# Routing logits of the first four groups computed apart from their values, which move to the end of the first phase; five routing batches in place of four

## The chip, the cores and the metric

The kernel runs on one core of one Trainium2 chip. The metric is device time of one execution in microseconds (us), lower is better. Engines are called PE (TensorE), DVE (VectorE), ACT (ScalarE), POOL (GpSimd) and SP (SyncE, which only issues transfers here).

## The reference, cut to what matters

```python
x  = L0_attn_x                      # (1, 4096, 256) float32
xn = (x - mean) / sqrt(var + 1e-5)
q, k, v = xn@Wq.T + bq, xn@Wk.T + bk, xn@Wv.T + bv
qk    = q @ k.T                     # 4096 x 4096
theta = 0.5 + 0.2*sigmoid(qk) + 0.15*tanh(qk) + 0.1*relu(qk)
s     = (softmax(theta) @ v) @ Wo.T + bo
gates = softmax(xn @ gate_w.T + gate_b)        # 8 experts
top_gates, top_idx = top_k(gates, 2)
f     = sum over the 2 picks of top_gates * (xn @ expert_w[e].T + expert_b[e])
out   = x + s * silu(f)
```

## The kernel before, in words

All 4096 tokens are held as 32 tiles of 128; two tiles make a group, so there are 16 groups (`NG`). Matrices are split into a high and a low part (`_hi`, `_lo`, float32r) and a product is three passes: hi*hi, hi*lo, lo*hi. Every engine's program is written out by hand, in order; engines wait for each other on counting semaphores.

**First phase.** x arrives in three transfers of 4, 12 and 16 tiles (`x_part`). For each tile DVE takes statistics (`bn_stats`); once per part a chain of some twenty small instructions (`layer_norm_terms`) makes `rstd` and `shift`: on DVE for part 0, on POOL for parts 1 and 2. Then group by group: ACT normalises in place (`normalise`, line 204), PE transposes into PSUM (`xn_transposes`, line 195), ACT copies the high part (`xn_high`, line 210), DVE subtracts to get the low part (`xn_low`, line 214), SP stores both. `values(f)` (line 442) multiplies group f by `vg`, 264 columns wide: 256 of the folded value and output weights and 8 of the gate, so one product gives the values and the routing logits. ACT copies values and logits out of PSUM (`split_v`, lines 506 and 507), DVE makes the low part of the values (line 557).

A loop over steps f holds the order: at step f each engine handles transposes of group f+2, normalising of group f+3 and values of group f; from step 16 on the step is `keys(f - 16)` (line 455), 12 matmuls that multiply the transposed x by `a` = Wk^T Wq.

**Routing.** Groups are routed in batches (`BATCHES`, of 2, 3, 5 and 6 groups; `BEND` holds their ends). For a batch DVE picks the two best experts (`pick_first`, `pick_second`, 12 small instructions, lines 589 to 611, ending in `both_done`); PE counts rows per expert (`ranks`, lines 466 to 469, after 6 filler matmuls of `busy`, line 188); DVE turns counts into addresses (`slots`, ends at line 624); POOL scatters the rows of x to DRAM, two indirect transfers per tile (line 429), 64 in all. POOL also folds `wq` and `wk` between batch 0 and batch 1 (line 277).

**Second phase.** Seven chunks of scores (`EARLY`, line 726) are computed ahead of the main attention loop, the last two with the expert units between them: `UNITS = (0, 0, 0, 0, 0, 20, 19)`. Five chunks run alone; after the sixth the units begin. PE then runs `busy(..., 16)`, 32 pieces, and transposes unit 0. SP loads unit rows (line 761) only after every scatter has landed (`scattered`) and the table of units is ready. The units' results are stored by ACT's queue (`expert_out_scratch`, line 832). After them comes the main attention loop, from about 230 us to the end.

Of the kernel before, what the change touches and what calls it, by code (L numbers as in the profile page):

```python
# [17 lines left out]
E = 8  # L18
# [12 lines left out]
BATCHES = (2, 3, 5, 6)  # L31
# [8 lines left out]
XROWS = E * REGION + SPARE * UR  # L40
XPARTS = (4, 12, 16)
# [47 lines left out]
def build(nc, x, wq, wk, wv, wo_t, small, gate_0, expert_rows, expert_0, bo, out):  # L89
# [6 lines left out]
    with ctx:  # L96
# [38 lines left out]
        x_all = sb("x_all", [P, NT, D], F32, phase12, "right")  # L135
        a_hi = sb("a_hi", [P, KD, D], F32R, phase12, "right")
# [40 lines left out]
        stats_done, qk_folded = sem("stats_done"), sem("qk_folded")  # L177
# [68 lines left out]

        with nc.Block() as block:

            with ExitStack() as ph:
# [13 lines left out]
                ps_b = ps("ps_b", [P, KD, D], ph)  # L263
# [28 lines left out]

                @block.gpsimd
                def _(pool):
# [10 lines left out]

                    layer_norm_terms(pool, nc.gpsimd, Steps(pool, ln_steps[1]), 1)

                @block.tensor
                def _(pe):
                    pe.wait_ge(pool_const, 6)  # L310
# [5 lines left out]
                    for h in range(KD):  # L316
                        for k in range(KD):
                            mm = nc.tensor.matmul(ps_b[:, h, :], wv_f[:, k, h * P:(h + 1) * P], wo_sb[:, k, :],
                                                  start=h > 0 and k == 0, stop=k == KD - 1)
                        if h == 0:  # L320
                            pe.wait_ge(pool_const, 6)
                            xn_transposes(pe, 0)
                    mm.then_inc(v_product, 1)

                @block.scalar
                def _(act):
# [3 lines left out]
                    normalise(act, 0)  # L330
                    xn_high(act, 0)
                    normalise(act, 1)
                    act.wait_ge(v_product, 1)
                    nc.scalar.copy(vg_hi[:, :, 0:D], ps_b[:]).then_inc(v_high, 1)

                @block.vector
                def _(dve):
# [14 lines left out]
                    def fold_values():  # L352
                        dve.wait_ge(v_in, 16)
                        dve.wait_ge(small_in, 16)
                        less_first(nc.vector, wv_f, wv_sb, 2).then_inc(v_folded, 1)

                    layer_norm_terms(dve, nc.vector, Steps(dve, ln_steps[0]), 0, beside=fold_values)
# [4 lines left out]
                    dve.wait_ge(w_steps, 1)  # L362
                    nc.vector.tensor_copy(vg_hi[:, :, D:], gw_f[:]).then_inc(w_steps, 1)
                    dve.wait_ge(w_steps, 2)
                    nc.vector.tensor_tensor(vg_lo[:, :, D:], gw_f[:], vg_hi[:, :, D:].bitcast(F32), ALU.subtract)
                    statistics(dve, range(XEND[0], XEND[1]))
                    xn_low(dve, 0)
                    dve.wait_ge(v_high, 1)
                    nc.vector.tensor_tensor(vg_lo[:, :, 0:D], ps_b[:], vg_hi[:, :, 0:D].bitcast(F32), ALU.subtract
                                            ).then_inc(v_low, 1)  # L370
# [4 lines left out]
            ps_v = ps("ps_v", [P, 2, GT, BANK], phase12)  # L375
# [5 lines left out]
            ENDS_STEP = NG + 3  # L381
# [31 lines left out]
            def _(pool):  # L413
                layer_norm_terms(pool, nc.gpsimd, Steps(pool, ln_steps[2]), 2)
                for b, end in enumerate(BEND):
                    if b == 1:
                        pool.wait_ge(small_in, 16)
                        pool.wait_ge(qk_in, 32)
                        less_first(nc.gpsimd, wq_f, wq_sb, 0)
                        less_first(nc.gpsimd, wk_f, wk_sb, 1).then_inc(qk_folded, 1)  # L420
                        pool.wait_ge(qk_folded, 1)
# [11 lines left out]
            def _(pe):  # L433
                def values(f):
                    pe.wait_ge(xt_lo, f + 1)
                    after(pe, v_lo, f - 1)
                    for t in range(GT):
                        n = 0
                        for k in range(KD):
                            hi, lo = (group(a, f)[:, k, t * P:(t + 1) * P] for a in (k_hi, k_lo))  # L440
                            for left, right in passes(hi, lo, vg_hi[:, k, :], vg_lo[:, k, :]):
                                mm = nc.tensor.matmul(ps_v[:, f % 2, t, 0:VG], left, right, start=n == 0, stop=n == 3 * KD - 1)  # L442
                                n += 1
# [27 lines left out]

                xn_transposes(pe, 1)
                busy(ps_a[:, 0, 0:P], 6)
                pe.wait_ge(v_low, 1)
                values(0)
                values(1)
                xn_transposes(pe, 2)
                xn_transposes(pe, 3)
                ranks(0)
                for f in range(2, 2 * NG):  # L480
                    if f + 2 < NG:
                        xn_transposes(pe, f + 2)
                    if f == A_STEP:
                        pe.wait_ge(qk_folded, 1)
# [5 lines left out]
                    if f - 1 in BEND[1:]:  # L490
                        ranks(BEND.index(f - 1))
                    if f < NG:
                        values(f)
                    else:
                        if f == NG:
                            pe.wait_ge(a_low, 1)
                        keys(f - NG)
# [5 lines left out]
            def _(act):  # L503
                def split_v(f):
                    act.wait_ge(vg_ready, f + 1)
                    nc.scalar.copy(vals[:, f * GT:(f + 1) * GT, 0:D], ps_v[:, f % 2, :, 0:D])
                    nc.scalar.copy(logits[:, f * GT:(f + 1) * GT, :], ps_v[:, f % 2, :, D:VG]).then_inc(v_hi, 1)
# [16 lines left out]
                xn_high(act, 1)  # L524
                split_v(0)
                normalise(act, 2)
                split_v(1)
                xn_high(act, 2)
                normalise(act, 3)
                xn_high(act, 3)  # L530
                normalise(act, 4)
                for f in range(2, 2 * NG):
                    if f + 2 < NG:
                        xn_high(act, f + 2)
                    if f + 3 < NG:
                        normalise(act, f + 3)
                    if f == 10:
                        act.wait_ge(qk_folded, 1)
# [3 lines left out]
                    if f < NG:  # L542
                        split_v(f)
                    else:
                        split_k(f - NG)
                    if f - NG - 2 in range(len(EW_PARTS)):
                        expert_high(f - NG - 2)
                    if f - 2 in BEND:
                        gate_exp(BEND.index(f - 2))

            @block.vector
            def _(dve):
                gate = Steps(dve, gate_steps)

                def split_v(f):
                    dve.wait_ge(v_hi, f + 1)
                    nc.vector.tensor_tensor(vals[:, f * GT:(f + 1) * GT, VW:VW + D], ps_v[:, f % 2, :, 0:D],
                                            vals[:, f * GT:(f + 1) * GT, 0:D].bitcast(F32), ALU.subtract
                                            ).then_inc(v_lo, 1)
# [701 lines left out]
```

## Time and profile before

| | |
|---|---|
| median of 3 executions | 976.13 us (972.63 to 978.5) |
| profiled execution, its own time | 972.68 us |
| its span | 970.5 us |
| TensorE clock over the span | 0.991 of full |
| PE busy | 923.4 us (95%) |
| DVE, ACT, POOL busy | 670.5, 627.8, 714.3 us |

The span is the time between the first and the last instruction in the trace; the profiled execution's own time is 2.2 us more. Times in the trace count from the start of the span.

### The profile page before, as it was taken

To read this page: it belongs to the slowest core of one execution; us is meant where nothing else is said; L and a number is where in the kernel's file an instruction comes from. 1 tells how busy PE (TensorE), PEld (TensorE's weight loads), DVE (VectorE), ACT (ScalarE), POOL (GpSimd) and SP (SyncE) were. 2 spreads that over 40 slices of the span, in tenths; PEclk is the share of its full clock that TensorE was granted. 3 is DMA by queue.
4 is the path that set the end of the run, shared out by engine and by line. 5 is a ranking of instruction groups with operands and counts; after the bars stand their busy time and mean duration, and the time that the engine had idled before them with its cause. 6 is when DMAs were issued, how large, how long until landed. Compare 5 with 4: busy or idle time off the path is not lost.

```text
span 970.5 us, 18978 instructions
## 1 busy us (share of the span) xinstructions
PE 923.4 (95%) x7556; PEld 910.6 (94%) x7556; DVE 670.5 (69%) x866; ACT 627.8 (65%) x777; POOL 714.3 (74%) x430
## 2 busy tenths in 40 slices
PE   5898979998899999999999999999999999999977
PEld 5888878988899999999999999999999999999977
DVE  7668664425777777777777777776767776767775
ACT  2664335544776767777767767677767676777654
POOL 2776720001899989989898989898989898999831
PEclk9899999999999999999999999999999999999999
DMA  9876447673011110101010101010101011110101
GB/s 309 274 249 205 153 138 246 213 235 109 11 34 34 33 52 16 61 6 61 13 54 23 50 22 45 23 45 28 39 28 39 31 36 34 34 34 12 39 17 44
DMA packets 53864, 75.94 MB, mean 78 GB/s; under 512 B 6034, under 2 KB 35219, under 8 KB 53395
## 3 DMA queue, kind: packets, MB, share of 16 engines
q1 hardware_dynamic: 41728, 47.72, 16.0%
q0 software_dynamic: 6144, 16.79, 5.5%
q10 hardware_dynamic: 5906, 10.24, 2.8%
q8 instruction: 60, 0.98, 0.4%
q14 instruction: 26, 0.20, 0.1%
HBM read 39.60 MB, written 35.13 MB: 77 GB/s over the span
## 4 chain that ended last, share of the span: by engine, by line
PE 78%; DVE 6%; ACT 6%; DMA 6%; issue 3%; POOL 1%; ACTq 0%; SPq 0%; DVEq 0%
PE ps_s L726 36%; PE ps_o L1028 12%; PE ps_o L1029 11%; PE ps_o L1030 11%; DMA expert_out_scratch<-y_sb 4%; PE ps_y L794 1%; PE ps_v L455 1%; ACT y_sb L828 1%; DMA x_all<-in_x 1%; ACT x_all L204 1%; DVE ring L748 1%; PE ps_v L442 1%; DVE p_lo L1157 1%; PE ps_x L195 1%; ACT th L733 1%
## 5 line engine op out<-in xcount | busy, mean ns | idle before, releaser
L1209 POOL TENSOR_TENSOR ring<-ring,top_z 128x1024 f32<-128x1024 f32 x120 | 289.6, 2414 | 110.0 <-ACT top_z L1077 109.0
L1215 POOL TENSOR_TENSOR p_lo<-ring,p_hi 128x1024 fp32r<-128x1024 f32 x118 | 285.0, 2415 | 53.2 <-ACT p_hi L1101 53.2
L726 PE MATMUL ps_s<-xq_hi,k_hi 128*128 128x256 f32 x1008 | 287.3, 285 | 10.6 <-DVE ring L753 8.8
L726 PE MATMUL ps_s<-xq_lo,k_hi 128*128 128x256 f32 x1008 | 285.6, 283 | 0.0
L726 PE MATMUL ps_s<-xq_hi,k_lo 128*128 128x256 f32 x1008 | 285.5, 283 | 0.0
L1028 PE MATMUL ps_o<-vals,p_hi 128*128 128x258 f32 x960 | 273.6, 285 | 3.0 <-DVE p_lo L1157 3.0
L1029 PE MATMUL ps_o<-vals,p_hi 128*128 128x256 f32 x960 | 271.5, 283 | 0.0
L1030 PE MATMUL ps_o<-vals,p_lo 128*128 128x258 f32 x960 | 271.1, 282 | 0.0
L753 DVE SCALAR_TENSOR_TENSOR ring<-ps_s,ring 128x1024 f32<-128x1024 f32 x126 | 153.8, 1221 | 124.5 <-ACT ps_s L737 124.5
L726 PEld LDWEIGHTS ps_s<-xq_hi,k_hi 128*128 128x128 f32 x1008 | 193.1, 192 | 12.0 <-DVE ring L753 9.8
L1101 ACT CAST p_hi<-ring 128x1024 fp32r<-128x1024 f32 x128 | 134.5, 1051 | 107.0 <-PE ps_o L1030 104.0
L726 PEld LDWEIGHTS ps_s<-xq_hi,k_lo 128*128 128x128 f32 x1008 | 193.6, 192 | 0.0
L726 PEld LDWEIGHTS ps_s<-xq_lo,k_hi 128*128 128x128 f32 x1008 | 193.3, 192 | 0.0
L733 ACT ACTIVATE th<-ps_s 128x1024 f32<-128x1024 f32 x126 | 129.6, 1028 | 98.2 <-PE ps_s L726 96.7
L1028 PEld LDWEIGHTS ps_o<-vals,p_hi 128*128 128x128 f32 x960 | 182.3, 190 | 3.4 <-DVE p_lo L1157 3.4
L745 DVE SCALAR_TENSOR_TENSOR zmax<-ps_s,zmax 128x1024 f32<-128x1024 f32 x110 | 134.7, 1224 | 69.7 <-ACT th L733 69.6
L1030 PEld LDWEIGHTS ps_o<-vals,p_lo 128*128 128x128 f32 x960 | 182.7, 190 | 0.0
L1029 PEld LDWEIGHTS ps_o<-vals,p_hi 128*128 128x128 f32 x960 | 182.5, 190 | 0.0
L748 DVE SCALAR_TENSOR_TENSOR ring<-ps_s,th 128x1024 f32<-128x1024 f32 x126 | 152.9, 1214 | 0.0
L1096 ACT ACTIVATE ring<-ring 128x1024 f32<-128x1024 f32 x128 | 134.5, 1051 | 2.1 <-DVE ring L1150 2.0
L737 ACT ACTIVATE ps_s<-ps_s 128x1024 f32<-128x1024 f32 x126 | 126.8, 1006 | 8.5 <-DVE ring L748 8.4
L429 POOL DMA_INDIRECT expert_rows_scratch<-x_all,slot x64 | 66.1, 1033 | 27.3 <-issue 24.7
(212 smaller groups left out, 1163.1 us busy)
## 6 DMA issues: line engine op xcount, KB each, us to landing
xr<-expert_rows_scratch SPq DMA_DIRECT2D x39, 256.0 KB, 3.4
expert_out_scratch<-y_sb ACTq DMA_DIRECT2D x39, 256.0 KB, 3.3
xn_t_scratch<-k_hi SPq DMA_DIRECT2D x16, 256.0 KB, 2.9
xn_t_scratch<-k_lo SPq DMA_DIRECT2D x16, 256.0 KB, 3.7
xq_hi<-xn_t_scratch SPq DMA_DIRECT2D x16, 256.0 KB, 2.6
xq_lo<-xn_t_scratch SPq DMA_DIRECT2D x16, 256.0 KB, 2.9
x_in<-in_x SPq DMA_DIRECT2D x32, 128.0 KB, 2.0
out_y<-x_in SPq DMA_DIRECT2D x32, 128.0 KB, 1.9
```

The lines of the kernel that those rows point to most:

```text
L726: mm = nc.tensor.matmul(chunk_ps(s)[:, kt, :], left, right, start=n == 0, stop=n == 3 * KD - 1)
L733: nc.scalar.activation(th[:], chunk_ps(s), ACT.Tanh, scale=0.5).then_inc(th_done, 1)
L745: nc.vector.scalar_tensor_tensor(zmax[:], chunk_ps(s), 0.0, zmax[:], ALU.max, ALU.max).then_inc(c_done, 1)
L748: nc.vector.scalar_tensor_tensor(ring[s % RING][:], chunk_ps(s), 0.0, th[:], ALU.max, ALU.add).then_inc(a_done, 1)
L753: nc.vector.scalar_tensor_tensor(er[:], chunk_ps(s), 1.5, er[:], ALU.mult, ALU.add).then_inc(b_done, 1)
L1028: nc.tensor.matmul(o[:, 0:VW], hi, v[:, 0:VW], start=begin, stop=False, skip_group_check=True)
L1029: nc.tensor.matmul(o[:, 0:D], hi, v[:, VW:VW + D], start=False, stop=False, skip_group_check=True)
L1030: mm = nc.tensor.matmul(o[:, 0:VW], lo, v[:, 0:VW], start=False, stop=end, skip_group_check=True)
L1096: nc.scalar.activation(er[:], er[:], ACT.Exp, scale=0.1).then_inc(exp_done, 1)
L1101: nc.scalar.copy(p_hi[:, e % PBUF], er[:]).then_inc(p_hi_done, 1)
L1209: nc.gpsimd.tensor_tensor(ring[d % RING][:], ring[d % RING][:], top_z[:, d // CPB % 2].broadcast_to([P, KPC, GW]), ALU.subtract).then_inc( ...
L1215: nc.gpsimd.tensor_tensor(p_lo[:, e % PBUF], ring[e % RING][:], p_hi[:, e % PBUF].bitcast(F32), ALU.subtract).then_inc(p_lo_done, 1)
```

## The change

The weights of the gate also go into a tile of their own, `gw_both` (8 high columns, then 8 low ones). For the first four groups (`AHEAD = BEND[1]` = 4) the logits come from `gate_logits(f)`: per tile two matmuls of 16 columns and two of 8. DVE adds the two halves out of PSUM (`sum_logits`). The values of those four groups are computed after those of groups 4 to 15 (`ORDER`), so the loop's step f now handles values number f-4 and the keys begin at step 20; the loop runs over f = 4 to 35. Batches are (2, 2, 3, 4, 5) groups; the last three are ranked at steps 8, 12 and 17. The fold of `wv` moves from DVE to POOL, that of `wq` and `wk` from POOL to ACT. POOL computes the layer-norm terms of part 2 only after it has scattered batch 0. Statistics on DVE are interleaved with the low parts. x's third part is loaded after `wq` and `wk`. In the second phase two fillers of 8 matmuls (ahead of chunks 3 and 4) are dropped. `UNITS` is as it was.

```diff
-BATCHES = (2, 3, 5, 6)
+BATCHES = (2, 2, 3, 4, 5)
+AHEAD = BEND[1]
...
+        def gate_logits(pe, f):
+            pe.wait_ge(gw_split, 1)
+            pe.wait_ge(xt_lo, f + 1)
+            after(pe, logits_done, f - 1)
+            for t in range(GT):
+                tokens = slice(f * GW + t * P, f * GW + (t + 1) * P)
+                both_sums = ps_g(f)[:, t].rearrange("p h e -> p (h e)")
+                for k in range(KD):
+                    nc.tensor.matmul(both_sums, k_hi[:, k, tokens], gw_both[:, k, :], start=k == 0, stop=False,
+                                     skip_group_check=True)
+                for k in range(KD):
+                    mm = nc.tensor.matmul(both_sums[:, 0:E], k_lo[:, k, tokens], gw_both[:, k, 0:E], start=False,
+                                          stop=k == KD - 1, skip_group_check=True)
+            mm.then_inc(logits_ready, 1)
...
                     load_x(sp, 1)
-                    load_x(sp, 2)
                     sp.dma_start(wq_sb[:], rows(wq)).then_inc(qk_in, 16)
                     sp.dma_start(wk_sb[:], rows(wk)).then_inc(qk_in, 16)
+                    load_x(sp, 2)
...
+                    less_first(nc.gpsimd, wv_f, wv_sb, 2).then_inc(v_folded, 1)
                     layer_norm_terms(pool, nc.gpsimd, Steps(pool, ln_steps[1]), 1)
...
+                    product(0)
+                    pe.wait_ge(pool_const, 6)
+                    xn_transposes(pe, 0)
+                    xn_transposes(pe, 1)
+                    gate_logits(pe, 0)
+                    gate_logits(pe, 1)
+                    product(1).then_inc(v_product, 1)
...
+                    statistics(dve, range(XEND[0], XEND[0] + 2))
                     xn_low(dve, 0)
+                    statistics(dve, range(XEND[0] + 2, XEND[0] + 6))
+                    xn_low(dve, 1)
+                    statistics(dve, range(XEND[0] + 6, XEND[1]))
...
+            ORDER = list(range(AHEAD, NG)) + list(range(AHEAD))
+            RANKS = {BEND[b] + 1: b for b in range(2, len(BATCHES))}
+            ENDS_STEP = NG + 6
...
-                layer_norm_terms(pool, nc.gpsimd, Steps(pool, ln_steps[2]), 2)
                 for b, end in enumerate(BEND):
                     if b == 1:
-                        less_first(nc.gpsimd, wq_f, wq_sb, 0)
-                        less_first(nc.gpsimd, wk_f, wk_sb, 1).then_inc(qk_folded, 1)
+                        layer_norm_terms(pool, nc.gpsimd, Steps(pool, ln_steps[2]), 2)
...
-                xn_transposes(pe, 1)
-                busy(ps_a[:, 0, 0:P], 6)
-                pe.wait_ge(v_low, 1)
-                values(0)
-                values(1)
+                ranks(0)
                 xn_transposes(pe, 2)
                 xn_transposes(pe, 3)
-                ranks(0)
-                for f in range(2, 2 * NG):
+                gate_logits(pe, 2)
+                gate_logits(pe, 3)
+                xn_transposes(pe, AHEAD)
+                pe.wait_ge(v_low, 1)
+                pe.wait_ge(logits_done, AHEAD)
+                ranks(1)
+                xn_transposes(pe, AHEAD + 1)
+                for f in range(AHEAD, NG + AHEAD + NG):
                     if f + 2 < NG:
                         xn_transposes(pe, f + 2)
+                    if f in RANKS:
+                        ranks(RANKS[f])
...
-                    if f < NG:
-                        values(f)
+                    if f - AHEAD < NG:
+                        values(f - AHEAD)
                     else:
-                        keys(f - NG)
+                        keys(f - AHEAD - NG)
...
                 for s in range(EARLY):
-                    if s in (3, 4):
-                        busy(ps_t[:, 0, 0, 0:P], 8)
```

DVE's order in the first phase is now: statistics of part 1 (12 tiles) with `xn_low(0)` and `xn_low(1)` between them, `sum_logits` 0 and 1, both picks of batch 0, low part of `vg`, two statistics, `slots(0)`, ten statistics, `xn_low(2)`, two statistics, `xn_low(3)`, `sum_logits(2)`, two statistics, `sum_logits(3)`, both picks of batch 1, `xn_low(4)`, `slots(1)`, `xn_low(5)`, and then the loop. In the loop the four parts of the expert weights are subtracted (`expert_diff`) at steps 19, 21, 22, 23 and their low parts (`expert_low`) made at steps 24 to 27; before, these were steps 17 to 20 and 20 to 23, where the keys began at 16.

## Rows read from the trace of the kernel before

**Rows 1.** The page: shares of the chain that ended last, by engine.
```profile
PE 78%; DVE 6%; ACT 6%; DMA 6%; issue 3%; POOL 1%; ACTq 0%; SPq 0%; DVEq 0%
```

**Rows 2.** Busy time by stretch: from:to, length, then each engine's; PEclk is TensorE's clock.
```profile
79.20:102.70 23.50, 22.46 (x182) 21.54 (x181) 20.30 (x36) 12.01 (x20) 15.92 (x13) 1.00 0.59 178
102.70:134.80 32.10, 26.58 (x210) 26.21 (x211) 22.12 (x31) 10.36 (x11) 18.93 (x20) 0.95 0.34 112
...
24.20:30.40 6.20, 4.54 (x20) 4.14 (x21) 4.07 (x17) 3.61 (x8) 4.18 (x20) 0.50 0.95 352
```

**Rows 3.** ACT's timeline: start, length, line; the copies of values 4, 5, 6, 10, 11 and 15.
```profile
38.46 0.57 ACT L506 CAST vals<-ps_v 128x512 fp32r<-128x512 f32 x1
...
40.78 0.57 ACT L506 CAST vals<-ps_v 128x512 fp32r<-128x512 f32 x1
...
46.80 0.59 ACT L506 CAST vals<-ps_v 128x512 fp32r<-128x512 f32 x1 [3.60 <-PE ps_v L442]
...
55.84 0.59 ACT L506 CAST vals<-ps_v 128x512 fp32r<-128x512 f32 x1
...
63.63 0.59 ACT L506 CAST vals<-ps_v 128x512 fp32r<-128x512 f32 x1 [5.42 <-PE ps_v L442]
...
71.24 0.59 ACT L506 CAST vals<-ps_v 128x512 fp32r<-128x512 f32 x1 [1.14 <-PE ps_v L442]
```

**Rows 4.** The chain that ended last, 12 to 105 us: start, length, what.
```profile
12.68 4.02 DVE stats L221 x12
...
45.23 1.54 PE ps_v L442 x12
56.59 1.73 PE ps_a L487 x8
58.32 1.34 PE ps_r L188 x12
59.84 2.01 PE ps_r L468 x18
...
79.17 1.46 PE ps_v L455 x12
...
95.00 1.65 PE ps_v L455 x12
96.73 5.92 PE ps_v L455 x48
102.65 1.45 issue
```

**Rows 5.** Groups of instructions up to 102.7 us: shapes, count, busy us, mean ns.
```profile
L214 DVE TENSOR_TENSOR k_lo<-ps_x,k_hi 128x512 fp32r<-128x512 f32 x16 | 10.9, 684 | 0.5
...
L577 DVE TENSOR_TENSOR ew_lo<-ew,ew_hi 128x1024 fp32r<-128x1024 f32 x4 | 4.8, 1206 | 0.0
```

**Rows 6.** POOL's timeline: layer-norm terms of part 2, scatters 1, 8 and 64, and a slow one.
```profile
24.94 0.24 POOL L228 TENSOR_TENSOR total<-stats 128x16 f32<-128x16 f32 x1 [1.94 <-DVE stats L221]
...
31.18 0.25 POOL L245 TENSOR_SCALAR shift<-newton 128x16 f32<-128x16 f32 x1
33.03 1.22 POOL L429 DMA_INDIRECT expert_rows_scratch<-x_all,slot  x1 [1.60 <-DVE slot L624]
...
42.16 0.96 POOL L429 DMA_INDIRECT expert_rows_scratch<-x_all,slot  x1 [0.30 <-issue]
...
88.86 2.62 POOL L429 DMA_INDIRECT expert_rows_scratch<-x_all,slot  x1 [0.30 <-issue]
...
128.25 0.96 POOL L429 DMA_INDIRECT expert_rows_scratch<-x_all,slot  x1 [0.30 <-issue]
```

**Rows 7.** PE's timeline at the start of the units: the filler and the transposes.
```profile
131.03 3.74 PE L188 MATMUL ps_t<-ident 128*128 128x128 f32 x32
...
135.81 0.66 PE L782 MATMUL ps_t<-ident,xr 128*128 128x128 f32 x4 [0.60 <-DMA xr<-expert_rows_scratch]
```

**Rows 8.** The page's transfers: count, KB each, median us from issue to landing.
```profile
expert_out_scratch<-y_sb ACTq DMA_DIRECT2D x39, 256.0 KB, 3.3
```

More of the change, by code:

```diff
@@ L309, in _, with product @@
                 def _(pe):
+                    def product(h):
+                        for k in range(KD):
+                            mm = nc.tensor.matmul(ps_b[:, h, :], wv_f[:, k, h * P:(h + 1) * P], wo_sb[:, k, :],
+                                                  start=h > 0 and k == 0, stop=k == KD - 1)
+                        return mm
                     pe.wait_ge(pool_const, 6)
@@ L350, in _ @@
                     statistics(dve, range(XEND[0]))
[L352 to L357, printed above, removed]
+                    layer_norm_terms(dve, nc.vector, Steps(dve, ln_steps[0]), 0)
+                    dve.wait_ge(small_in, 16)
                     dve.wait_ge(gate_in, 16)
@@ L440, in values @@
                             hi, lo = (group(a, f)[:, k, t * P:(t + 1) * P] for a in (k_hi, k_lo))
-                            for left, right in passes(hi, lo, vg_hi[:, k, :], vg_lo[:, k, :]):
-                                mm = nc.tensor.matmul(ps_v[:, f % 2, t, 0:VG], left, right, start=n == 0, stop=n == 3 * KD - 1)
+                            for left, right in passes(hi, lo, vg_hi[:, k, 0:width], vg_lo[:, k, 0:width]):
+                                mm = nc.tensor.matmul(ps_v[:, i % 2, t, 0:width], left, right, start=n == 0, stop=n == 3 * KD - 1)
                                 n += 1
@@ L503, in _, with split_v @@
             def _(act):
[L504 to L507, printed above, removed]
+                def split_v(i):
+                    f = ORDER[i]
+                    tiles = slice(f * GT, (f + 1) * GT)
+                    act.wait_ge(vg_ready, i + 1)
+                    if f >= AHEAD:
+                        nc.scalar.copy(logits[:, tiles, :], ps_v[:, i % 2, :, D:VG])
+                    nc.scalar.copy(vals[:, tiles, 0:D], ps_v[:, i % 2, :, 0:D]).then_inc(v_hi, 1)
                 def split_k(g):
@@ L649, in _ @@
+                statistics(dve, range(XEND[1], XEND[1] + 2))
+                slots(0)
+                logit_diffs(0)
+                statistics(dve, range(XEND[1] + 2, XEND[1] + 12))
                 xn_low(dve, 2)
-                slots(0)
+                statistics(dve, range(XEND[1] + 12, XEND[1] + 14))
                 xn_low(dve, 3)
-                logit_diffs(0)
-                for f in range(2, 2 * NG):
+                sum_logits(2)
+                statistics(dve, range(XEND[1] + 14, XEND[2]))
@@ L654, in _ @@
+                sum_logits(3)
+                pick_first(1)
+                pick_second(1)
+                xn_low(dve, AHEAD)
+                slots(1)
+                xn_low(dve, AHEAD + 1)
+                gate_weights(0)
+                logit_diffs(1)
+                for f in range(AHEAD, NG + AHEAD + NG):
                     if f + 2 < NG:
                         xn_low(dve, f + 2)
-                    if f in BEND[1:]:
+                    if f in BEND[2:]:
                         pick_first(BEND.index(f))
@@ L667, in _ @@
+                    if f in RANKS:
+                        logit_diffs(RANKS[f])
                     if f == A_STEP + 1:
```

149 lines of the change are left out of this document (80 added, 69 removed).

## The prediction

> **What bounds the kernel now.** I read the page first: the chain that ended last is 78% PE [rows 1], most of it in the main loop after 230 us, which the change does not touch. So the question is when that loop is reached, and I went through the first 135 us with the busy times by stretch, then the chain, then each engine's timeline.
>
> Three regimes follow one another. Up to 31 us PE mostly waits; its clock is at the lower level, 1.2 GHz, from 24.2 to 30.4 us, after it had waited for group 2 [rows 2]. From 38 us the copies of values come 2.32 us apart (38.46 to 40.78) when nothing disturbs them [rows 3]: that is ACT's work for one group (high part, normalising, values, logits) with one short wait for the transposes. Each routing batch tears a hole in this: values 6 come 6.02 us after values 5 [rows 3]. From 79.17 us PE multiplies keys without a hole, in 23.5 us with 22.46 busy [rows 2, 4]. Then a chain of scores and DVE work of fixed length, 32.1 us, leads to the units; DVE is busy for 22.1 of them [rows 2].
>
> Beside all this POOL scatters rows from 33.03 to 129.2 us [rows 6]. PE runs its filler from 131.03 to 134.77 and does not wait for the first unit's rows; it waits 0.60 us for the second's [rows 7]. So scatter and PE arrive almost together, with PE's side setting the end.
>
> **The change part by part.** I work against the profiled execution (972.68 us, span 970.5), and carry the difference to the median of 976.13.
>
> *The start, up to step 5: +1.9.* The statistics of part 1 (12.68 to 16.70) get two low parts between them, 0.6 each beyond overlap, so they end near 17.95 [rows 4, 5]. POOL needs 6.5 us for a set of layer-norm terms (24.94 to 31.43) [rows 6]: part 1's are ready near 24.5, some 1.3 later than now, less what the shorter part saves. POOL then scatters eight times, 1.30 us apart (33.03 to 42.16 is seven) [rows 6], to 34.9, and only then does part 2's terms, to 41.4. Group 8 is normalised in step 5, just before that step's copy, which took place at 40.78 [rows 3]; with 1.0 us of normalising after 41.4 the copy comes no sooner than 42.4: +1.6. By PE's path (groups 2 and 3 transposed and their logits taken at the low clock, batch 1 picked and ranked before group 5's transposes) I get about +1.9, an estimate. Ends: +1.6, and +4 if all 32 logit matmuls and the fillers run at the low clock. I take +1.9. The fold of `wv` on POOL lies in POOL's idle time ahead of 16.7 us; the fold of `wq` and `wk` on ACT and the first product lie between 18 and 24 us, where ACT waits for POOL's terms. If that cover were gone, it would cost ACT four passes, about 2 us.
>
> The logit matmuls have no row of their own shape. The nearest small ones are those of the ranks, 18 pieces in 2.01 us, 0.11 each [rows 4]; from below they cost nothing, since the two groups' 16 lie in PE's idle time. The Trainium skill ("TensorE: Matmul & The Clock Gate", Back-to-back issue gap) gives a sustained 81 ns for a pair of weight load and 128-column matmul; by that the pair of groups would take 1.3 us where 0.11 each gives 1.8, a start 0.5 us sooner. The trace's pieces, slower than that, have the say.
>
> *Steps 5 to 15: -0.45.* Batch 2 is three groups, as batch 1 was, ranked with the same lag behind its last logits: the same hole, 3.4 us after 0.3 is caught up, at step 8 instead of 6 [rows 3]. From step 10 on the product of `wk` and `wq` (1.73), a filler (1.34) and the ranks follow one another on PE, as they did between 55.84 and 63.63 [rows 3, 4]; batch 3 has 8 tiles instead of 10, four pieces at 0.11 less. The copies of steps 5 to 15 take what they took. So step 15's copy, at 71.24 now, falls at 71.24 + 1.9 - 0.45 = 72.7.
>
> *The tail of the values: +5.95 - 0.65.* Now it is 7.93 us from that copy to the second key at 79.17, with one key inside and the last batch, 12 tiles, picked and ranked [rows 3, 4]. Afterwards one value stands in place of the key, and the batch has 10 tiles: 0.45 less ranking, about 0.2 less picking. Then three more values (1.5 each) [rows 4], and sixteen keys where fifteen were left. In all four more products on PE, at 1.49: 5.95. This is the core of it: values 0 to 3 were made where PE was idle or waited on ACT, and now stand in a row on the engine that sets the end.
>
> *The keys: -1.7.* Fifteen keys took 23.5 us; undisturbed ones come 1.45 us apart (four in 5.92, less the tail of the last), disturbed ones 1.73 (95.00 to 96.73) [rows 4]. The disturbance is DVE's expert work: eight pieces of 1.2 beside a low part of 0.68 per key [rows 5]. Now one piece falls before the keys, routing is over, and PE may run three keys ahead, so DVE catches up in time: 1.7 us come back. Ends: 0 and -1.7.
>
> *Fixed chain and units: -0.6.* The two fillers dropped ahead of chunks 3 and 4 take 0 to +1.2: chunk 3 may run at the low clock, but ACT's next pass on it waits for DVE, busy with the unit table, some 3 us later. I take 0. Scatter: start 24.5, 64 at 1.30, the terms' 6.5, and at most the 13 us by which the present run exceeds that spacing (96.2 against 83.2): done by 127 [rows 6], against a need that moves out to 136. So unit 1's wait of 0.60 goes [rows 7].
>
> Sum: 1.9 - 0.45 + 5.95 - 0.65 - 1.7 - 0.6 = +4.45. Profiled execution 977.1; median 976.13 + 4.45 = 980.6.
>
> **The rivals.**
>
> *A. As above*, 980.6; with its ends (start +1.6 to +4, keys 0 to -1.7, chunk 3 up to 1.2) 978.5 to 985, or 977.5 if the holes are a little smaller. Chance 0.50.
>
> *B. The holes close (not slower).* The inputs of the values are ready four groups ahead, so PE might fill the picks' waits better, and the pick of the last batch (now a hole of more than 5 us with its ranking) could overlap with value 12. If 2 us of waiting go there and 2 in the earlier holes, the sum is +0.5: 976.6. Against it: PE's order is fixed, and the ranks stand ahead of the next values as before. Chance 0.20.
>
> *C. The units run faster (faster than before).* 39 stores of 256 KB land in 3.3 us each [rows 8] and pace the units. If the scatter's earlier end let them land 0.3 us sooner, 39 of them would give back 11 us: 969. It decides from about 0.25 us each. Against it: the scatter is over before the first store now, too. Chance 0.08.
>
> *D. More stalls (slower).* The keys keep their disturbance (+1.7), the start is at +4, each batch's hole is 1 us longer, for there is one batch more in tight places: +8.5, 984.6. Chance 0.17.
>
> *E. Scatter in the way (slower).* POOL issues eight scatters before part 2's terms. One of the present scatters takes 2.62 us instead of 0.96, beside DVE's work on the expert weights [rows 6]. If all eight did so amid DVE's statistics, the terms would be 13 us late, and so would group 8: 993. The Trainium skill ("SBUF — State Buffer", Who interferes with whom) describes such a thing: a DVE instruction that holds the port pair it shares with GpSimd keeps descriptors from being written. Chance 0.05.
>
> **How the numbers follow.** About 0.5%, 4.9 us, is what a measurement of this kernel can tell from no change; three executions of before lie 5.9 apart. Slower by over 0.5% (above 981.0): D, E and 0.20 of A's 0.50, 0.42 together. Faster: C and a little of B by scatter of the measurement, 0.11. Within: the rest, 0.47. The range leaves out E and C and ends at 973 and 987.
>
> **What would show it.** Values start near 39 us; step 5's copy at 42 to 43; POOL's second set of terms ends near 41; the last ranks end near 80, value 15 near 84.5, the last key near 107.5, against 102.65; the first unit's transposes near 139; scatter over by 127; unit phase and main loop as long as before. A last key before 104, or a shorter unit phase, would prove me wrong; so would group 8 normalised after 43 us.

## The result: slower, and later by more than forecast up to the units

| | before | changed |
|---|---|---|
| median of 5 executions each, same chip | 974.14 us (971.4 to 978.5) | 981.51 us (980.52 to 983.87) |
| ratio to before, 95% interval | | 1.0086 [1.0061, 1.011] |
| span of the profiled execution | 970.5 us | 979.4 us |

Slower by 0.86%, beyond the 0.5% that can be told. The median, 981.5, lies near the forecast 980.6, but the difference does not: the forecast was +4.45 us, and measured are +8.9 in the spans of the two profiled executions and +7.4 in the medians. The way to it differs as well. The page of the changed kernel, the shares of its chain (before: [rows 1]):

```profile
PE 83%; DVE 6%; ACT 5%; DMA 3%; issue 2%; POOL 1%; ACTq 0%; DVEq 0%
```

PE has an even larger share of the chain. To see where the time goes, I lay six landmarks of the two traces side by side:

| landmark, us from the span's start | before | changed | later by | forecast |
|---|---|---|---|---|
| copy of values at step 5 | 40.78 | 45.15 | 4.4 | 1.9 |
| copy of values at step 15 | 71.24 | 75.20 | 4.0 | 1.45 |
| last ranks done, next product starts | 79.17 | 83.85 | 4.7 | 0.8 |
| last key ends | 102.65 | 113.44 | 10.8 | 5.05 |
| first unit's transposes | 134.77 | 146.20 | 11.4 | 5.05, and 0.6 less right behind |
| end of the span | 970.5 | 979.4 | 8.9 | 4.45 |

ACT's timeline of the changed kernel, the copies of values at steps 5 and 15 and the one that follows the last ranks (before: [rows 3]):

```profile
45.15 0.61 ACT L552 CAST vals<-ps_v 128x512 fp32r<-128x512 f32 x1
...
75.20 0.59 ACT L552 CAST vals<-ps_v 128x512 fp32r<-128x512 f32 x1
...
86.53 0.59 ACT L552 CAST vals<-ps_v 128x512 fp32r<-128x512 f32 x1 [9.40 <-PE ps_v L482]
```

The last line shows the hole of the last batch: ACT waits 9.40 us for a product that stands behind the ranks. (A hole is a stretch in which no value is produced, as a batch is picked and ranked.) The chain that ended last, changed kernel, from 29 us to the units (before: [rows 4]; start, length, what):

```profile
29.00 0.57 PE ps_v L263 x2
...
32.55 0.97 PE ps_x L198 x4
33.52 2.56 PE ps_r L191 x12
...
37.34 0.48 PE ps_x L198 x4
...
40.28 2.65 PE ps_v L482 x12
...
64.94 1.34 PE ps_r L191 x12
...
80.22 3.20 PE ps_r L508 x18
...
83.85 6.04 PE ps_v L482 x36
...
89.97 4.55 PE ps_v L495 x36
...
94.64 18.81 PE ps_v L495 x156
113.44 1.45 issue
...
137.36 5.28 PE ps_s L796 x24
```

The same work stands here with two durations. Twelve filler pieces take 2.56 us at 33.52 and 1.34 at 64.94. Eighteen pieces of ranks take 3.20 us at 80.22, where 18 took 2.01 before [rows 4]. Twelve matmuls of a value take 2.65 at 40.28 against 1.54 before [rows 4]. The busy times by stretch tell why; the column after POOL's is TensorE's granted clock, 0.50 being 1.2 GHz and 1.00 being 2.4 GHz (before: [rows 2]):

```profile
16.60:22.70 6.10, 6.05 (x24) 5.72 (x25) 5.69 (x23) 2.26 (x7) 3.19 (x16) 0.50 1.07 401
29.00:36.10 7.10, 7.10 (x34) 7.10 (x35) 5.10 (x20) 2.42 (x5) 5.56 (x10) 0.50 0.87 304
79.70:87.00 7.30, 7.22 (x38) 7.22 (x39) 1.75 (x8) 0.47 (x1) 5.58 (x6) 0.58 1.04 308
90.00:113.40 23.40, 23.40 (x194) 23.24 (x194) 20.15 (x30) 12.91 (x20) 18.29 (x16) 1.00 0.56 171
```

In the first three stretches PE is busy nearly without a pause (6.05 of 6.10 us in the first), mostly at the low clock; the keys, in the fourth, run at the upper level. From 79.7 to 87.0 us, just behind the hole of the last batch, PE is late because of its clock alone. In the kernel before, the stretch behind the same hole ran at the upper level: its 22 pieces of ranks took 2.46 us, 0.11 each. Chain of before, these ranks and then chunk 5:

```profile
76.49 2.46 PE ps_r L468 x22
...
126.67 4.53 PE ps_s L726 x24
```

POOL did nearly what was forecast: first scatter, the eighth, the last instruction of part 2's terms, and the last scatter (before: [rows 6]):

```profile
25.17 1.22 POOL L468 DMA_INDIRECT expert_rows_scratch<-x_all,slot  x1 [0.33 <-DVE slot L679]
...
34.29 0.96 POOL L468 DMA_INDIRECT expert_rows_scratch<-x_all,slot  x1 [0.30 <-issue]
...
41.41 0.25 POOL L248 TENSOR_SCALAR shift<-newton 128x16 f32<-128x16 f32 x1
...
121.91 0.96 POOL L468 DMA_INDIRECT expert_rows_scratch<-x_all,slot  x1 [0.30 <-issue]
```

At the units PE has no wait left in front of its transposes (before: [rows 7]), and SP's last wait ahead of its first load of unit rows is for DVE's table, 9.4 us, and not for the scatter. PE's timeline, then SP's waits:

```profile
142.47 3.73 PE L191 MATMUL ps_t<-ident 128*128 128x128 f32 x32
146.04 1.04 PE L852 MATMUL ps_t<-ident,xr 128*128 128x128 f32 x8
```

```profile
SPq L839 <- DMA expert_rows_scratch<-x_all,slot: 12.4, 1, 12.4
...
SPq L841 <- DVE table L965: 9.4, 1, 9.4
```

The stores of the units landed in a median of 3.4 us (before: [rows 8], 3.3).

**How to weigh the runs below.** What lies behind the first transposes differs from run to run in ways that no edit here makes. The main loop from its first to its last block took 644.6 us in some profiled executions and 647.3 in others, and the stretch from the transposes to that loop took 96.8 to 100.9 (102.5 in e10, with a wait of its own). Two to four us of an early gain can vanish in these. For the main loop and what follows it the granted clock tells the two cases apart. Busy times of e1 and of the changed kernel over the loop's first 20 us, then from the start of its last block to the end, changed kernel and before:

```profile
243.00:263.00 20.00, 15.57 (x102) 14.87 (x100) 14.19 (x12) 11.49 (x13) 12.30 (x6) 0.83 0.00 1
...
244.80:264.80 20.00, 15.29 (x123) 14.68 (x123) 15.67 (x14) 13.03 (x14) 13.62 (x6) 1.00 0.00 1
...
889.40:979.40 90.00, 78.68 (x645) 77.22 (x643) 62.26 (x72) 55.57 (x64) 51.22 (x26) 1.00 0.09 29
...
879.00:970.50 91.50, 80.15 (x645) 78.68 (x643) 62.26 (x72) 55.57 (x64) 51.26 (x26) 0.98 0.10 28
```

All six profiles with the longer loop (e1, e3, e4, e7, e9, e12) have low clock in its first 20 us, where PE is busy for some 15 to 16 of 20 us, and none of the eight others has, the changed kernel and before among them. The last 90 us of the changed kernel have none until their very end, those of before, 1.5 us longer, have some from 935 us on.

So each experiment has two gauges: the end of the last key (its copy by ACT starts 0.04 us later and stands for it, 113.48 in the changed kernel, 102.69 before), and the ratio, which is what counts. The first is the sharper one, but it is read from one execution, and not exact: from step 15's copy to the last key's, the same instructions take 38.3 us in the changed kernel and in e6, 36.7 in e1 and e9, none of which edits that part. Its last 18 pieces of ranks took 3.20 us in the changed kernel, 2.60 in e1 and 2.38 in e9, so the low clock lasts longer in some executions. A gain of up to 1.6 us at the last key proves nothing by itself. Of the ratios below only those of e4, e11 and e12 are clear of the changed kernel's 1.0086 [1.0061, 1.011] or nearly so; the others' intervals overlap it by more.

### The profile page after: what moved, and what is told of

Read it like the earlier page. It is cut to its first block, busy times and chain, and to the rows that moved or that the text cites. A ratio compares the mean times of both kernels' runs of the same rounds, so it can differ in the third digit from the quotient of the medians.

```text
span 979.4 us, 19014 instructions
## 1 busy us (share of the span) xinstructions
PE 931.5 (95%) x7558; PEld 918.4 (94%) x7558; DVE 673.9 (69%) x893; ACT 629.7 (64%) x780; POOL 710.7 (73%) x427
## 4 chain that ended last, share of the span: by engine, by line
PE 83%; DVE 6%; ACT 5%; DMA 3%; issue 2%; POOL 1%; ACTq 0%; DVEq 0%
PE ps_s L796 36%; PE ps_o L1096 11%; PE ps_o L1097 11%; PE ps_o L1098 11%; PE ps_y L864 3%; DMA expert_out_scratch<-y_sb 3%; PE ps_v L495 2%; PE ps_v L482 2%; DVE ring L818 1%; PE ps_t L852 1%; ACT y_sb L896 1%; PE ps_x L198 1%; DVE p_lo L1225 1%; ACT x_all L207 1%; ACT th L803 1%
```

## The experiments

Two theories went in. The first: the low clock at the start and in the tail (from step 15's copy to the last key) is what the forecast missed. The rival: the additional products and the batches' holes cost what they cost at any clock. Edits are against the changed kernel unless said otherwise.

**e1, fillers at the start.** `keep(n)` is `busy` on a free part of `ps_v`.

```diff
+                    keep(7)
                     pe.wait_ge(pool_const, 6)
                     xn_transposes(pe, 0)
...
                 ranks(0)
+                keep(9)
                 xn_transposes(pe, 2)
                 xn_transposes(pe, 3)
+                keep(3)
                 gate_logits(pe, 2)
                 gate_logits(pe, 3)
...
                 xn_transposes(pe, AHEAD + 1)
+                keep(5)
```

> The changed kernel with filler matmuls in PE's waits up to step 4 (7 ahead of the transposes of group 0, 9 after the first ranks, 3 ahead of the logits of group 2, 5 ahead of the transposes of group 6). Theory that the low clock set the late start: PE's clock stays at the upper level in 12 to 43 us, the copy of step 5 falls from 45.1 to about 42.5 us, the last key from 113.4 to about 110.8, the time to 2.5 us less than the changed kernel's (about 979). Rival, that DVE and POOL set the start and PE's clock is hidden: the copy of step 5 stays within 0.5 us of 45.1. A limit for both: part 2's layer-norm terms end at about 41.7, so the copy cannot come before about 42.6.

Measured: 981.96 us, ratio 1.0075 [1.0047, 1.0102]; step 5's copy at 45.23, so nothing gained there (the last key's copy is at 112.06, 1.4 sooner, but those 1.4 us arise in the tail, which the edit leaves alone). But the fillers did less than meant. Busy times of e1:

```profile
12.30:16.60 4.30, 2.31 (x16) 1.80 (x16) 3.38 (x9) 2.23 (x5) 0.00 (x0) 1.00 1.10 349
16.60:22.70 6.10, 5.99 (x24) 5.66 (x25) 5.69 (x23) 2.22 (x7) 3.13 (x16) 0.51 1.06 392
29.00:36.10 7.10, 6.47 (x34) 6.45 (x35) 5.39 (x21) 1.99 (x4) 5.55 (x9) 0.60 0.84 289
```

The clock is up at 12.3 us and low from 16.6 on, while PE is 5.99 of 6.10 us busy, with the matmuls of the logits, 16 and 8 columns wide, first in the row; ahead of 16.6 PE had been busy for 2.31 of 4.30 us. The chain of e1 has the same for groups 2 and 3:

```profile
29.76 0.22 PE ps_v L269 x2
...
32.07 0.42 PE ps_v L269 x2
```

The pair takes 0.22 us at first and 0.42 some 2 us later, with a pause of 0.23 us between and one of 1.04 ahead of the logits. In this form (fillers ahead of the logits would keep the clock) the theory was thus not tested, as the clock did not stay up, and a finer one took its place: the narrow matmuls themselves do not hold the clock.

The Trainium skill ("TensorE: Matmul & The Clock Gate", Back-to-back issue gap) has 81 ns for a pair of weight load and 128-column matmul. These narrower ones take 110 ns each at the upper level, so the trace does not agree, and the 0.11 of the forecast was the right price for that level. At the lower one, where the changed kernel has them, 16 took 3.55 us (29.00 to 32.55), 0.22 each.

**e9, fillers between the logits too.** As e1, with `keep(2)` ahead of each pair of logit matmuls.

> The kernel with fillers up to step 4 and, on top, two 128-column filler matmuls ahead of each pair of the narrow logit matmuls (16 or 8 columns); the logits are the same. In the run with fillers between the logits' stretches only, PE's clock fell while PE was issuing the logit matmuls themselves (30.65 us), without a wait before it. Theory, that the narrow matmuls do not keep the clock up: now it stays at the upper level from 26 to 43 us, the last fillers and ranks before step 4 take 1.3 and 0.7 us instead of 2.6 and 1.3, and the copy of step 5 falls to 42.7 to 43.7 instead of 45.2. Rival, that the clock falls for another reason (POOL's and DVE's work, or the phase of its control): it falls again at about 30 us and the copy stays at 45 or later, for the fillers cost 0.9 us per group by themselves.

Measured: 982.78 us, 1.0107 [1.0079, 1.0135]; step 5's copy at 46.10. The same stretches, e9:

```profile
16.60:22.70 6.10, 5.97 (x50) 5.67 (x48) 4.04 (x18) 1.43 (x5) 3.17 (x16) 1.00 1.06 395
29.00:36.10 7.10, 6.50 (x58) 6.50 (x59) 3.43 (x12) 0.84 (x2) 5.55 (x8) 1.00 0.84 289
```

With 128-column fillers between them the clock stays at the upper level through both stretches, at the same busy time as in e1; the pause ahead of the second stretch's logits is there too, 1.27 us. That wide pieces between the narrow ones keep the upper level here is shown; what narrow ones alone do, with no pause ahead of them, is not. Nor is it shown that the low clock costs the start its 2.5 us: two groups' logits with their fillers took 5.5 us where 3.55 stood, more than the clock gave back. What it gave back can be read behind the ranks. Chain of e9, the transposes behind batch 1's ranks:

```profile
39.43 0.48 PE ps_x L201 x4
```

From there to step 5's copy it is 6.67 us, against 7.81 in the changed kernel (37.34 to 45.15): 1.1 us sooner, with the clock up. An estimate for the start without low clock and without additional fillers: the logits 1.8 us shorter (16 at 0.11 instead of 0.22), 0.5 less from there to the ranks, which then wait for DVE's pick and no longer for the filler (3.01 us in e9, 3.53 in the changed kernel), and these 1.1. That is 3.4 us, more than the whole miss; POOL's terms, done at 41.66, would then bind. No run shows it.

**e2, fillers in the tail.**

```diff
-                    busy(ps_r[:, 2 * P:3 * P], 6)
+                    busy(ps_r[:, 2 * P:3 * P], 14 if b == len(BATCHES) - 1 else 6)
```

> The changed kernel with 14 filler matmuls instead of 6 ahead of the last batch's ranks only. Theory, that the low clock from 81 to 87 us cost about 1.2 us in the ranks and 1.5 us in values 13 to 15: the 18 pieces of the last ranks take 2.0 us instead of 3.2, the last key ends near 110.8 instead of 113.4, the time is 2.5 us less than the changed kernel's. Rival, that something else holds the ranks and values there: no change, or 0.2 more.

Measured: 979.21 us, 1.0074 [1.0044, 1.0104]. The last key's copy is at 110.04, 3.4 sooner; 0.3 of them stand already at step 5 (44.82), ahead of the edit. Chain of e2, then its busy times:

```profile
79.91 2.01 PE ps_r L508 x18
...
82.14 2.89 PE ps_v L482 x24
...
85.09 1.66 PE ps_v L482 x12
86.75 4.33 PE ps_v L495 x36
```

```profile
79.70:87.00 7.30, 7.24 (x62) 7.07 (x62) 3.05 (x11) 1.57 (x4) 5.63 (x6) 1.00 1.05 322
```

The ranks are back at 2.01 us and the three values take 4.61 instead of 6.12: the tail's part of the theory holds. Of the 3.4 us the ratio shows 0.12%, 1.2 us, and its interval does not tell that from nothing.

**e3, one pass for the last four values.** The four values at the end are multiplied hi*hi only (this leaves out two of the three passes; the end of each sum is set to match).

```diff
-                            for left, right in passes(hi, lo, vg_hi[:, k, 0:width], vg_lo[:, k, 0:width]):
+                            pairs = passes(hi, lo, vg_hi[:, k, 0:width], vg_lo[:, k, 0:width])
+                            pairs = pairs if i < NG - AHEAD else pairs[:1]
+                            for left, right in pairs:
```

> The changed kernel with the values of groups 0 to 3 (the last four) made of one pass (high times high) instead of three; the low passes of these four are left out of the computation. Theory, that the four products stand in a row on PE: value 12 is hidden behind the pick of the last batch, so the three others save 2 x 0.5 each at the upper clock, 3.0 us, and up to 4.0 at the low one; last key near 109.5 to 110.5, time 3 to 4 us less. Rival, that ACT and DVE (copy and low part of each value, about 1.3 us a group) hold this stretch: under 1 us less.

Measured: 980.78 us, 1.0063 [1.0041, 1.0086]; the last key's copy at 112.04, 1.4 sooner. Chain of e3:

```profile
79.86 3.64 PE ps_r L510 x18
...
83.92 0.95 PE ps_v L484 x4
...
84.89 0.60 ACT vals L554
...
85.52 0.70 DVE vals L612
...
86.35 1.19 PE ps_v L484 x4
```

With 12 matmuls where 36 stood, the way from the ranks' end to the keys shrinks from 6.1 to 3.6 us only, and now runs through ACT's copy and DVE's low part as well. Of these 2.5 us only 1.4 are left at the last key: the clock stayed low into the keys (the first 36 matmuls took 5.53 us, against 4.55 in the changed kernel). And 1.4 is what e1 has without an edit here, so the last key decides nothing; the chain does. Between the theories, then: the products do stand on the path, but 1.5 of their 6.1 us is clock (e2).

**e4, five batches in the kernel before.** An edit of before: the batches of the change, the values where they were.

```diff
-BATCHES = (2, 3, 5, 6)
+BATCHES = (2, 2, 3, 4, 5)
```

(With the step at which DVE computes batch 0's gate weights set to 4, so that it does not fall into batch 1.)

> The kernel before with the batches (2, 2, 3, 4, 5) and nothing else (the weights of batch 0 are made one step earlier, which the order of the waits needs). Theory, that each batch tears a hole of its own in the loop: one more hole of 3.2 us, and 0.45 and 0.65 less in the last two; last key near 104.8 instead of 102.65, time 2 us more than before. Rival, that small batches are hidden by ACT's pace: last key within 0.7 us of 102.65, time the same.

Measured: 976.83 us, 1.0037 [1.0005, 1.007]; the last key ends at 108.40, 5.75 later than in before. That is over half of what the whole change does up to there, and 2.7 times what I expected (2.15). It is read from an execution of 980.25 us, 3.4 above e4's median; the ratio, 0.37%, stands for 3.6 us. Copies: step 2 at 35.57 (33.82), step 5 at 45.26 (40.78), step 15 at 74.72 (71.24). Busy times of e4, at the new second batch and at the last ranks:

```profile
26.00:33.00 7.00, 6.67 (x32) 6.67 (x33) 3.30 (x17) 1.93 (x5) 3.90 (x18) 0.50 0.72 249
79.30:83.70 4.40, 4.37 (x23) 4.38 (x24) 0.57 (x1) 0.00 (x0) 3.36 (x4) 0.57 1.11 358
```

The low clock in the tail needs no moved value: 18 pieces took 3.59 us here with the values where they were. (e11 below has it with before's own batches, so it is not the smaller last batch either.) The start is late here too: step 5's copy comes at 45.26, as in the changed kernel, behind the ranks of the additional batch, 2.56 us of filler and 1.28 for 6 pieces at the low clock. The batches' 5.75 and the 5.95 forecast for the products make more than the 10.8 of the whole change; the low stretches at 26 and 79 us stand in both kernels, and I take them for the part that is counted twice. No run shows that.

**e5, two values early.** `LAG = 2`: values 0 and 1 follow `ranks(0)`, two instead of four stand last. The order, without the waits, copies and statistics that move with it:

```diff
-            ORDER = list(range(AHEAD, NG)) + list(range(AHEAD))
+            ORDER = list(range(LAG)) + list(range(AHEAD, NG)) + list(range(LAG, AHEAD))
```

> The changed kernel with the values of groups 0 and 1 made right after the first ranks (PE otherwise waits there), those of groups 2 and 3 last; the loop is two steps shorter and the expert work stands two steps earlier. Theory: two products of 1.5 us leave the row at the end, 3 us, and the start gains nothing or loses up to 1.5 for the two copies and low parts that ACT and DVE now make there; last key near 110.5 to 112, time 1.5 to 3 less than the changed kernel's. Rival, that the position of the values does not matter since the last batch's pick sets the end: no change.

Measured: 979.01 us, 1.007 [1.0041, 1.0099]; step 5's copy at 46.02, the last key's at 111.35, 2.1 sooner. Two products fewer behind the ranks would be 4.1 us at the changed kernel's 6.12 for three; the start pays 0.9 for them, and the one that is left takes 2.64 us instead of 2.04.

**e7 and e8, four batches.** `BATCHES = (2, 2, 6, 6)`, alone and together with e5's edit.

> The changed kernel with batches (2, 2, 6, 6) instead of (2, 2, 3, 4, 5): the ranks of group 4 to 9 stand at step 11, those of 10 to 15 at step 17. Theory, one hole per batch: the hole at step 8 (3.4 us) goes, the ranks at step 11 grow by 0.9 and the last ones by 0.45 to 0.9; last key near 111.5, time about 2 less. Scatter of batch 2 starts near 66 us instead of 56, 48 transfers of 1.3 us follow it, so it ends near 133, before the need at about 144. Rival, that scatter becomes the bound: units' first transposes wait.

> Both together: the values of groups 0 and 1 early, and batches (2, 2, 6, 6). If the two effects add up: last key 3.5 to 5 us sooner than the changed kernel's 113.4, time about 977. If they share a cover: no better than the better of the two alone.

Measured: e7 981.27 us, 1.0094 [1.0057, 1.013], last key's copy at 111.94 (1.5 sooner). e8 980.05, 1.008 [1.0056, 1.0105], copy at 108.98 (4.5 sooner). For e7 0.7 us of the 1.5 stand already at step 15 (74.47 instead of 75.20); the rest lies within what the same tail varies by. The last scatter moves from 121.9 to 134.3 and 135.7 us, and the ratio gains nothing that can be told.

**e6, the two fillers back.**

```diff
+                    if s in (3, 4):
+                        busy(ps_t[:, 0, 0, 0:P], 8)
```

> The changed kernel with the two fillers of 8 matmuls ahead of chunks 3 and 4 put back. Chunk 5 took 5.28 us in the changed kernel and 4.53 before. Theory, that the missing fillers let the clock fall earlier and so make chunk 5 slower: chunk 5 is back at 4.5, the time 0.75 less. Rival, that the clock's fall there does not depend on them: no change.

Measured: 981.68 us, 1.0104 [1.0069, 1.014]. Chain of e6, chunk 5:

```profile
137.50 3.14 PE ps_s L796 x24
```

Chunk 5 takes 3.14 us where the changed kernel has 5.28 (its clock 0.53 there, 1.00 here), and the first transposes come 2.0 sooner. Yet the main loop's first block comes at 244.95 against 244.83: from the first transposes to it, 100.9 us instead of 98.8. That the fillers keep chunk 5 from the low clock holds; a gain in the time was not there.

**e10, everything that moved the keys sooner** (e5, e7, e2 and e6 in one).

> The changed kernel with all that helped by itself: values of groups 0 and 1 early, batches (2, 2, 6, 6), 14 fillers ahead of the last ranks, the two fillers ahead of chunks 3 and 4. If the gains add: last key near 106 (108.98 with the first two, 3 less by the clock in the last ranks and values), first transposes of the units near 136.5 to 138, time 974 to 976, about that of before. If the clock's fall moves elsewhere: last key 108 to 109, no gain over 980.

Measured: 978.37 us, 1.0053 [1.0028, 1.0078], last key's copy at 108.16. Still slower than before. (The profiled execution, 981.50, is the slowest of six.) PE's timeline of e10 shows what takes the place of the late keys:

```profile
142.40 0.63 PE L863 MATMUL ps_t<-ident,xr 128*128 128x128 f32 x4 [2.10 <-DMA xr<-expert_rows_scratch]
```

With the last scatter at 136.20 (121.91 in the changed kernel) PE now waits 2.10 us for the unit's rows. What the larger batches save on PE, POOL's later scatter takes back in part.

**e11 and e12, fillers in the kernel before.** e11 edits before:

```diff
                 values(0)
                 values(1)
+                busy(ps_a[:, 0, 0:P], 14)
...
-                    if s in (3, 4):
-                        busy(ps_t[:, 0, 0, 0:P], 8)
+                    if s in (3, 4, 5):
+                        busy(ps_t[:, 0, 0, 0:P], 14 if s == 5 else 8)
```

e12 adds e2's line (14 fillers ahead of the last ranks), and ran on another chip beside its own executions of before.

> The kernel before with 14 fillers after value 1 (PE waits there from 20.9 to 24.2 us and then ran at the low clock up to 30.6) and 14 ahead of chunk 5 (PE waits from 123 to 126.6 and chunk 5 took 4.53 us instead of 2.87). If the low clock there lies on the path: copy of step 4 at 36.3 instead of 38.5, last key 2.2 sooner, chunk 5 1.6 shorter, time 3 to 4 less than before. Rival, that scatter then holds the units (it ended at 131.7 just ahead of the need): last key 2.2 sooner, but the units' first transposes stay near 134.6, nothing gained.

> The kernel before with its fillers after value 1 and ahead of chunk 5, and now 14 instead of 6 ahead of the last batch's ranks as well. In the run without these the clock fell in the last ranks (22 pieces in 4.08 us, against 2.46 in the kernel before), which ate the microsecond won at the start. Theory: the last ranks take 2.5 us again, the last key ends near 101.5 instead of 103.4, and the time is 3 to 5 us less than before. Rival, scatter: its first unit load went out at 130.08 in that run; if it goes out at the same time, PE cannot transpose before 133, and of the 1.9 us only 0.8 are kept.

Measured: e11 970.65 us against 973.0 for before, 0.9974 [0.9949, 0.9999]; e12 967.52 against 971.34, 0.9967 [0.9942, 0.9992]. In e11 the copy at step 4 came 0.94 us sooner, but the last ranks, which had run at the upper level in before, now fell to the lower one: its chain, then e12's:

```profile
75.55 4.08 PE ps_r L468 x22
```

```profile
73.54 2.46 PE ps_r L468 x22
...
99.69 1.45 issue
...
123.61 3.14 PE ps_s L727 x24
```

With the fillers e12 has the last key at 99.69 (before 102.65), chunk 5 at 3.14 us and the first transposes at 130.32 (134.77). Some 4.5 us sooner there, and 0.33% in the ratio, 3.2 us. Both versions beat both kernels, by little: each interval ends just below 1.

## Why the forecast was right in its direction and wrong in several steps

The sum forecast +4.45 us; the two profiled executions lie 8.9 us apart. The sum was worked against before's profiled execution, which makes 977.1, where 981.5 was measured. It was then put on the median of three executions, 976.13, which is 3.45 above that execution and 2 above the median of five, 974.14. So 980.6 came near 981.5 by luck: a sum too small by half stood on a base that was too high. The direction was right, though my own chances had given "no change that can be told" a little more (0.47) than "slower" (0.42). The terms, one by one:

- **The start (forecast +1.9): mis-sized.** This is the largest of the steps that failed. It was +4.4; I had named +4 as the end that comes if the logits and the fillers run at the low clock, and they did. POOL's path, which I took for the floor, was right (terms done at 41.66, forecast 41.4) and did not bind: group 8 was normalised at 44.22, after the 43 that I had named as proof against me. On PE the first product began at 40.28 instead of near 39 and took 2.65 us instead of 1.54; these two make up the miss. I had seen low clock in that very stretch of before [rows 2] and named it for the transposes and logits of groups 2 and 3, but the only price that I gave a logit, 0.11, is of the upper level (it was 0.22), and I took +4 for the far end. How much of the miss is clock stays open: e9 had the clock up and was not sooner, but shows 1.1 us of it behind the ranks. Nor did I undo, one at a time, the other moves in this stretch (the folds, the order of the statistics, the later load of x's third part).
- **Steps 5 to 15 (-0.45): right.** 30.46 us became 30.05, -0.41. The holes did not close, so rival B was wrong.
- **Ranks in the tail (-0.65): wrong in sign.** The wait-and-rank part took +0.7. Fewer pieces did mean less work, but 18 of them ran at the low clock, 3.20 us for 2.01. Shown by e2.
- **Four more products (+5.95): right in kind, mis-sized by the clock.** Three values took 6.12 us with the gap instead of 4.5. With the clock up (e2) they and one key make 4.61 + 1.47 = 6.08.
- **The keys (-1.7): right.** Sixteen in 23.47 us, 1.47 each, where fifteen took 23.48; the forecast was 23.25.
- **The last key** was thus 10.8 us late instead of 5.05: 2.5 from the start, 1.35 from the ranks, 1.6 from the values, 0.2 from the keys.
- **The fixed chain and the units (-0.6): the wait of unit 1 went, as forecast, but the chain ahead of it grew.** From the last key to the first transposes it took 32.76 us instead of 32.12, +0.64, where I had 0; chunk 5 took 5.28 us instead of 4.53. I looked for the price of the dropped fillers at chunk 3; it is at chunk 5 (e6 shows that fillers take it away), and no gain in the time came of taking it away.
- **Behind the first transposes (0 beyond that wait): 2.5 us came back.** 11.4 us late there, 8.9 at the end. The main loop took 644.6 us in both. The stretch to it was 1.0 us shorter (0.6 of that is unit 1's wait), and what lies behind the start of its last block 1.5 shorter, 90.0 us instead of 91.5, with a clock of 1.00 instead of 0.98. The same split is in the experiments (90.0, 91.5 or 92.7 us, by how much low clock fell into it), in kernels that are alike there. So these 1.5 us are the execution's and not the change's; of the last 0.4 no run tells whose they are.
- **Rivals.** C (units faster): stores at 3.4 us, not shorter, as the scatter had been no bound. E (scatter in the way): none of the first eight was slow, 1.22 us for the first and 0.96 or 0.97 for each of the others, with DVE at work beside them. The Trainium skill ("SBUF — State Buffer", Who interferes with whom) has an instruction of DVE or GpSimd that takes the port pair they share block the other one; these eight rows show no such block. D (more stalls) came closest: its +8.5 is near the +8.9 of the spans, and it had the start at +4, but it had the rest in longer holes and disturbed keys. The keys were not disturbed; the last hole did get longer, by PE's clock in its ranks. Its size came near by other terms than its own.

## What to carry to other kernels

Price PE's work at the clock that the stretch will have after the edit, and not the one that it has now: look at what PE does just before, and keep both levels as ends. Add a sum to the execution that it was worked against; put on another base, a wrong sum can look right. When work moves from a place where an engine idles to a row at the end, its whole length counts, and pieces that shrink behind a wait may run slower than the larger ones did. Judge an early edit at the last landmark that still belongs to it, and let the ratio say how much of it survives.

## What the runs showed of the hardware that was not expected

- The clock went down at matmuls of 16 and 8 columns though PE was hardly idle among them: 0.51 in e1 with PE 5.99 of 6.10 us busy, 1.00 in e9 at 5.97 with 128-column pieces between. PE had waited ahead of them in both (busy for 2.31 of 4.30 us in e1, 3.12 in e9).
- The hole before the last ranks was followed by the upper level in before, by the lower one in the changed kernel, in e4, and in e11, where PE had done almost the same just ahead of it. With 6 fillers in the hole the clock fell during the last ranks in ten of eleven profiled executions, all but before's; with 14 it stayed up in all three (e2, e10, e12). So the fillers settle it here, and the one row of before that I priced the tail by was the exception. What tips it without them stays open.
- The main loop, the same code and data throughout, took 644.6 us in some profiled executions and 647.2 to 647.4 in others, with nothing between: the longer ones, and they alone, have low clock in the loop's first 20 us (0.83 there in e1, 1.00 in the changed kernel), at the same work. What decides whether the clock falls there is open.
- Over the executions of before, the mean granted clock of the span ran from 0.980 to 0.995 and the time from 979.7 to 966.9 us, the longer times at the lower clocks for the most part; the changed kernel's five had 0.977 to 0.982. One profile of each kernel is one draw from such a spread.
